# A block's rows through DRAM: one write in SBUF's order and a return by quadrant of S, and first lookups in two banks

## The chip, the core and the metric

The kernel runs on one core of one Trainium2 chip. TensorE multiplies matrices into PSUM, VectorE and ScalarE (ACT in the rows) read PSUM and SBUF, GpSimd (POOL) issues the gathers from the embedding tables, and SyncE (SP) issues all other transfers. They run by themselves and wait for one another on semaphores; 16 DMA engines move the data. The metric is the device time of one execution in microseconds.

## What is computed

A recommendation tower for a batch of 2048. Of 40 tables one row of 32 numbers each is looked up; each pair of the 40 rows is joined by a 32 x 32 matrix of its own to one number (780 pairs); these numbers and 16 dense inputs go through a small network.

```python
e = jnp.stack([tbl_0[ids[:, 0]], ..., tbl_39[ids[:, 39]]], axis=1)       # 2048 x 40 x 32
iidx, jidx = jnp.triu_indices(40, k=1)
z = jnp.einsum('bpd,pde,bpe->bp', e[:, iidx], bilinear_matrices, e[:, jidx])   # 2048 x 780
h = jnp.concatenate([z, dense_ctx], axis=1)
h = jnp.maximum(h @ W_top1 + b_top1, 0.0)      # 796 x 512
h = jnp.maximum(h @ W_top2 + b_top2, 0.0)      # 512 x 256
y = h @ W_top3
```

## The kernel before

**Chunks, blocks, steps.** The batch is worked in 8 chunks of 256. The 40 fields stand in 10 blocks of 4. A chunk has 55 steps (`GROUPS`), one for each pair of blocks n and m with m up to n; block n is first used at step n(n+1)/2 (`FIRST`: 0, 1, 3, 6, 10, 15, 21, 28, 36, 45). Chunk 0 and the last chunk have code of their own, the six between run in a loop of two.

**A step.** TensorE multiplies the rows of block n, as they lie in S, by columns of the weights W into one half of `t_ps` (`transform`, L445, three or four matmuls). VectorE multiplies this by the rows of block m in X (`multiply`, L678). TensorE sums the products of four steps at a time into `z_ps` (`sum_pairs`, L459, at steps 5, 9, 13 and so on). The network of the chunk before (38 products, `mlp_matmul`, L479) is dealt over the steps, up to two in one; in the last chunk its own network follows as well (L494, L531). A `transform` waits for the product two steps back.

**A block's rows.** Blocks 0 and 1 are small tables, looked up by matmuls with one-hot rows: VectorE or ScalarE builds the rows, `look_up` (L430) multiplies four times for a field, two fields share the bank `hot_ps`, and `mask` (L668) picks the right quarter into `picked`. Blocks 2 to 9 are gathered by GpSimd, 8 gathers a block, into a ring of four buffers E (L390); a buffer is free when the block four earlier is turned. `turn` (L418, L421) brings a block's rows into `turn_ps` with the embedding's numbers along the partitions. ScalarE keeps them in X (L564) and, rounded, as heads in HL (L567); VectorE subtracts to get the tails (`take_tails`, L653). HL is a ring of two.

**Into S by way of DRAM.** S wants, for each of the four fields of a block, heads and tails in quadrants of 32 partitions, twice: quadrants 0 and 2 hold heads, 1 and 3 tails. [...] In `load_s` SP waits for the tails, issues two writes (L287, heads and tails, each with the four fields outermost), waits until both have landed, waits until the block that had the slot of S is done, and issues one return (L295), whose source is read twice over for the two halves of S:

```python
for part in range(2):
    sp.dma_start(t_rows[n, part].rearrange("d a b -> a d b"), HL[:, ring, part, :].bitcast(F32)).then_inc(rows_out[ring], FULL)
sp.wait_ge(rows_out[ring], (turn_of(c, n) // HL_RING + 1) * 2 * FULL)
sp.dma_start(S[:, slot, :, :].rearrange("p a b -> p (a b)").bitcast(F32),
             t_rows[n].rearrange("h d a b -> (h d) (a b)").unsqueeze(0).broadcast_to([2, P // 2, PER * CHUNK])
             ).then_inc(s_in[slot], FULL)
```

**What sets the order.** SP's program is written out by hand, and what stands behind a wait on SP waits as well. In a middle chunk it is: two `qp` loads (ids for the lookups), `dense`, blocks 4, 5, 6, a `qp`, block 7, a `qp`, blocks 8 and 9, ids, blocks 0 to 3 of the next chunk, and the store of y. When a block is turned is set by three tables of steps: `TURN_STEP` for blocks 4 to 9 of a chunk, `FIRST_TURN_STEP` for chunk 0, and `NEXT_TURN_STEP` (blocks 0 to 3 of the next chunk, at steps 40, 49, 51, 53). In chunk 0 the weights come in 26 pieces through a ring of four; ScalarE rounds each (`split_heads`, L559) and VectorE takes its tails (`split_tails`, L648), four pieces before the steps and one at each of the first 22 steps. The slot of S for blocks 0 to 9 is 0, 1, 2, 3, 0, 1, 2, 0, 1, 3.

Of the kernel before, what the change touches and what calls it, by code (L numbers as in the profile page):

```python
# [10 lines left out]
P = 128  # L11
# [92 lines left out]
TURN_STEP = {4: 4, 5: 8, 6: 14, 7: 21, 8: 29, 9: 37}  # L104
# [56 lines left out]
def build_tower(nc, t_ids, t_hot_ids, t_hot, tables, t_m, t_w1, t_w2, t_cols, t_dense, t_ident, t_pick, t_out, t_qp, t_rows):  # L161
    with ExitStack() as ctx:
# [102 lines left out]
        def _(sp):  # L265
# [17 lines left out]
            def load_s(c, n):  # L283
                slot, ring = S_SLOT[n], n % HL_RING
                sp.wait_ge(tails, turn_of(c, n) + 1)
                for part in range(2):
                    sp.dma_start(t_rows[n, part].rearrange("d a b -> a d b"), HL[:, ring, part, :].bitcast(F32)).then_inc(rows_out[ring], FULL)  # L287
                sp.wait_ge(rows_out[ring], (turn_of(c, n) // HL_RING + 1) * 2 * FULL)
                if S_RANK[n]:
                    before = max(m for m in range(n) if S_SLOT[m] == slot)  # L290
                    sp.wait_ge(t_ready, c * NG + FIRST[before] + before + 1)
                elif c:
                    before = max(m for m in range(BLOCKS) if S_SLOT[m] == slot)
                    sp.wait_ge(t_ready, (c - 1) * NG + FIRST[before] + before + 1)
                sp.dma_start(S[:, slot, :, :].rearrange("p a b -> p (a b)").bitcast(F32),  # L295
                             t_rows[n].rearrange("h d a b -> (h d) (a b)").unsqueeze(0).broadcast_to([2, P // 2, PER * CHUNK])
                             ).then_inc(s_in[slot], FULL)
# [109 lines left out]
        def _(pe):  # L407
# [16 lines left out]
            def look_up(c, f, first=False):  # L424
                if f % 2 == 0 and not first:
                    pe.wait_ge(masked, mask_of(c, f // 2))
                pe.wait_ge(oh_built, look_up_of(c, f) + 1)
                terms = [(t, part) for t in range(QT) for part in range(2)]
                for t, part in terms:
                    last = pe.matmul(hot_ps[:, f % 2 * CHUNK:(f % 2 + 1) * CHUNK], T[:, f, t, part, :], oh[:, f % OH_RING, t, :],  # L430
                                     start=((t, part) == terms[0]), stop=((t, part) == terms[-1]))
                last.then_inc(oh_used, 1)

            def transform(c, g, par, first):
# [3 lines left out]
                if m == 0:  # L438
                    slot = S_SLOT[n]
                    pe.wait_ge(s_in[slot], (c * S_USES[slot] + S_RANK[n] + 1) * FULL)  # L440
# [59 lines left out]
            def chunk(c, par, first=False, last=False):  # L500
                for step in range(NG):
                    for ahead, n in turns_at(step, first, last):
                        turn(c + ahead, n)
                    if step in LOOK_UP_STEP and not last:
                        look_up(c + 1, LOOK_UP_STEP[step])
# [36 lines left out]
            for b in range(HOT):  # L542
                for f in range(b * PER, (b + 1) * PER):
                    look_up(0, f, first=(f == 0))
                turn(0, b, first=(b == 0))
# [9 lines left out]
        def _(act):  # L555
# [5 lines left out]
            def keep_turned(c, n, par, first=False):  # L561
# [3 lines left out]
                if not first:  # L565
                    act.wait_ge(rows_out[ring], (c * (BLOCKS // HL_RING) + n // HL_RING) * 2 * FULL)
# [62 lines left out]
            split_heads(1)  # L629
            act.wait_ge(cols_in, FULL)  # L630
            keep_turned(0, 0, 0, first=True)
            split_heads(2)
            keep_turned(0, 1, 0, first=True)
# [10 lines left out]
        def _(dve):  # L644
# [21 lines left out]
            def mask(c, k):  # L666
                dve.wait_ge(oh_used, look_up_of(c, 2 * k + 2))
                nc.vector.scalar_tensor_tensor(picked[:, k % 2 * 2:k % 2 * 2 + 2, :], qp[:, k % 2, 1, :, :], way_of,  # L668
                                               hot_ps[:, :].rearrange("p (f b) -> p f b", f=2), ALU.is_equal, ALU.mult
# [18 lines left out]
            def chunk(c, par, first=False, last=False):  # L688
                for g in range(NG):
# [5 lines left out]
                    if g in MASK_AFTER and not last:  # L695
                        mask(c + 1, MASK_AFTER[g])
# [13 lines left out]
            for k in range(2 * HOT):  # L710
                for f in (2 * k, 2 * k + 1):
                    build_first(f)
                mask(0, k)
                split_tails(k)
                if k % 2 == 1:
                    take_tails(0, k // 2, 0)
            take_tails(0, HOT, 0)
            chunk(0, 0, first=True)
# [81 lines left out]
```

## Time and profile before

| | us |
|---|---|
| time, median of 3 runs | 1554.91 (1550.36 to 1556.45) |
| the profiled execution's own time | 1552.93 |
| its span, first to last instruction | 1550.7 |
| TensorE busy (matmuls) | 810.6 |
| VectorE busy | 594.7 |
| GpSimd busy | 498.6 |
| ScalarE busy | 207.7 |

The mean granted clock of TensorE is 0.755 of full speed; the two levels that the rows show are 1.00 and 0.50, 2.4 and 1.2 GHz. Busy times are sums over the span: an engine that is busy half of the time need not have room, and one that is idle may be waiting for a transfer. In the chain of the work that ended last, each piece is what released the next one; times of instructions are their own durations, and the idle time before them stands in brackets with what ended it.

### The profile page before, as it was taken

The page shows a single profiled execution, that of the slowest core. Times are in us where ns is not written, and L with a number is a line of the kernel's source. Part 1 is how long each engine was busy: PE and PEld are TensorE (multiplying, and loading weights), DVE is VectorE, ACT ScalarE, POOL GpSimd, SP SyncE. Part 2 cuts the span into 40 slices and gives each one's busy share as a digit, 9 for nine tenths or more (in the row PEclk, how much of TensorE's full clock was granted, in tenths as well). Part 3 has the DMA queues.
Part 4 walks back from the last instruction along what each step waited for, and adds up shares of the span by engine and source line. Part 5 has one row for each costly group of instructions (what it writes and reads, how often), then busy time and mean ns, then how long its engine had stood idle before and what let it go on. Part 6 is the DMA issues. An engine that isn't in the chain of part 4 may idle for free.

```text
span 1550.7 us, 16405 instructions
## 1 busy us (share of the span) xinstructions
PE 810.6 (52%) x6160; PEld 560.2 (36%) x6160; DVE 594.7 (38%) x607; ACT 207.7 (13%) x460; POOL 498.6 (32%) x516
## 2 busy tenths in 40 slices
PE   2032525356563467545663475734675456635777
PEld 2021313234342344334442353423453344424554
DVE  4143534234351245323442243512454234432454
ACT  2021302002120022001020021200220011200100
POOL 7512322344233324333323442333243323234000
PEclk9975677677785678776786687866787767866889
DMA  4434321221111211121111211112111111111110
GB/s 144 133 104 134 115 71 44 60 68 54 48 59 54 69 54 49 56 68 54 54 48 59 66 55 45 58 56 70 56 47 57 63 55 54 48 60 55 48 37 13
DMA packets 61100, 98.55 MB, mean 64 GB/s; under 512 B 11864, under 2 KB 42336, under 8 KB 60896
## 3 DMA queue, kind: packets, MB, share of 16 engines
q1 hardware_dynamic: 44640, 89.07, 17.0%
q0 software_dynamic: 16384, 8.42, 3.6%
q8 instruction: 53, 0.87, 0.2%
q14 instruction: 23, 0.19, 0.0%
HBM read 76.40 MB, written 21.05 MB: 63 GB/s over the span
## 4 chain that ended last, share of the span: by engine, by line
DMA 66%; PE 15%; issue 9%; DVE 6%; SPq 3%; ACT 1%; DVEq 0%; ACTq 0%
DMA s_rows<-HL 31%; DMA S<-s_rows 29%; PE t_ps L445 5%; PE z_ps L459 5%; DMA out_y<-y 4%; PE mlp_ps L479 2%; DVE prod L678 2%; SPq L287 2%; DVE HL L653 1%; DMA stage<-in_m 1%; PE hot_ps L430 1%; DVE W L648 1%; DVE picked L668 1%; ACT HL L567 1%; PE turn_ps L421 1%
## 5 line engine op out<-in xcount | busy, mean ns | idle before, releaser
L678 DVE TENSOR_TENSOR prod<-t_ps,X 128x1024 f32<-128x1024 f32 (+1 forms) x440 | 506.3, 1172 | 827.0 <-PE t_ps L445 640.8
L390 POOL DMA_INDIRECT E<-in_tbl,idx x512 | 498.4, 974 | 929.5 <-PE turn_ps L421 756.3
L445 PE MATMUL t_ps<-S,W 128*128 128x256 f32 x1680 | 361.8, 353 | 705.4 <-DMA S<-s_rows 543.2
L445 PEld LDWEIGHTS t_ps<-S,W 128*128 128x128 f32 x1680 | 284.8, 236 | 796.9 <-issue 476.6
L459 PE MATMUL z_ps<-prod,picks 128*32 128x256 f32 x3360 | 254.8, 441 | 0.0
L459 PEld LDWEIGHTS z_ps<-prod,picks 128*32 128x32 f32 x3360 | 115.5, 124 | 112.1 <-issue 61.3
L479 PE MATMUL mlp_ps<-z,stage 128*128 128x256 f32 x392 | 149.2, 490 | 2.5 <-ACT h L587 2.4
L564 ACT ACTIVATE X<-turn_ps 128x256 f32<-128x256 f32 x80 | 30.6, 383 | 721.6 <-PE turn_ps L421 677.9
L479 PEld LDWEIGHTS mlp_ps<-z,stage 128*128 128x128 f32 x392 | 85.5, 255 | 11.1 <-ACT h L587 5.6
L430 PE MATMUL hot_ps<-oh,T 128*128 128x256 f32 x256 | 51.3, 330 | 27.1 <-DVE oh L662 21.1
L653 DVE TENSOR_TENSOR HL<-X,HL 128x256 fp32r<-128x256 f32 x80 | 33.9, 425 | 64.5 <-ACT HL L567 64.4
L430 PEld LDWEIGHTS hot_ps<-oh,T 128*128 128x128 f32 x256 | 39.8, 209 | 39.5 <-issue 29.6
L575 ACT ACTIVATE apart<-qp,cols 128x256 f16<-128x256 f16 x112 | 50.6, 501 | 1.0
L648 DVE TENSOR_TENSOR W<-stage,W 64x960 fp32r<-64x960 f32 x26 | 30.1, 1157 | 38.7 <-ACT W L559 38.0
L559 ACT ACTIVATE W<-stage 128x960 fp32r<-128x960 f32 x26 | 25.7, 1002 | 119.5 <-DMA stage<-in_m 119.4
L587 ACT ACTIVATE h<-mlp_ps,cols 128x256 f32<-128x256 f32 x28 | 13.3, 473 | 199.3 <-PE mlp_ps L479 199.3
L582 ACT ACTIVATE z<-z_ps 128x256 f32<-128x256 f32 x48 | 18.4, 384 | 144.7 <-PE z_ps L459 144.7
L479 PE MATMUL mlp_ps<-h,stage 128*128 128x256 f32 x112 | 36.5, 416 | 0.0
L578 ACT ACTIVATE oh<-apart 128x512 fp32r<-128x512 f16 x56 | 35.3, 630 | 1.8
L421 PE MATMUL turn_ps<-ident,E 128*128 128x128 f32 x128 | 33.1, 351 | 0.9 <-ACT HL L567 0.9
L567 ACT ACTIVATE HL<-turn_ps 128x256 fp32r<-128x256 f32 x80 | 30.3, 379 | 21.2 <-DMA s_rows<-HL 21.2
L421 PEld LDWEIGHTS turn_ps<-ident,E 128*128 128x128 f32 x128 | 21.6, 182 | 16.6 <-issue 13.4
(33 smaller groups left out, 130.0 us busy)
## 6 DMA issues: line engine op xcount, KB each, us to landing
S<-s_rows SPq DMA_DIRECT2D x80, 512.0 KB
s_rows<-HL SPq DMA_DIRECT2D x160, 128.0 KB
stage<-in_m SPq DMA_DIRECT2D x26, 480.0 KB, 15.1
E<-in_tbl,idx POOLq DMA_INDIRECT x512, 3.4
qp<-qp_rows SPq DMA_DIRECT2D x32, 256.0 KB, 3.4
stage<-in_w SPq DMA_DIRECT2D x1, 1792.0 KB, 8.7
z<-in_hot SPq DMA_DIRECT2D x1, 1024.0 KB, 5.3
dense<-in_dense SPq DMA_DIRECT2D x8, 128.0 KB, 3.7
```

What stands on the lines that cost most here:

```text
L390: pool.indirect_dma_start(out=E[:, e % E_RING, bt, s * EMB:(s + 1) * EMB], out_offset=None, in_=tables[f], in_offset=bass.IndirectOffsetOn ...
L421: last = pe.transpose(turn_ps[:, bt * P:(bt + 1) * P], E[:, e % E_RING, bt, :], ident[:, :])
L430: last = pe.matmul(hot_ps[:, f % 2 * CHUNK:(f % 2 + 1) * CHUNK], T[:, f, t, part, :], oh[:, f % OH_RING, t, :], start=((t, part) == terms[ ...
L445: last = pe.matmul(t_ps[:, (g + par) % 2, a, :], W[:, end - P:end], S[:, S_SLOT[n], a, :], start=True, stop=True)
L459: last = pe.matmul(z_ps[a * EMB:(a + 1) * EMB, 0:CHUNK], pick[:, EMB - PER - PER * k:2 * EMB - PER - PER * k], prod[:, g % PROD_RING, a, : ...
L479: last = pe.matmul(out, weights, x, start=(k == 0), stop=(k == MLP_DEPTH[n] - 1))
L567: nc.scalar.activation(HL[:, ring, 0, :], turn_ps[:, 0:CHUNK], ACT.Copy).then_inc(turn_free, 1)
L575: last = nc.scalar.activation(apart[:, t, :], qp[:, f // 2 % 2, 0, f % 2, :], ACT.Abs, bias=minus_q[:, t:t + 1])
L578: nc.scalar.activation(oh[:, f % OH_RING, :, :], apart[:, :, :], ACT.Relu, bias=1.0, scale=-1.0).then_inc(oh_built, 1)
L648: nc.vector.tensor_tensor(W[P // 2:P, part], raw[n % RAW_RING][P // 2:P, :], W[P // 2:P, part].bitcast(F32), ALU.subtract).then_inc(weight ...
L653: nc.vector.tensor_tensor(HL[:, n % HL_RING, 1, :], X[:, x_slot(n, par), :], HL[:, n % HL_RING, 0, :].bitcast(F32), ALU.subtract).then_inc ...
L678: nc.vector.tensor_tensor(prod[:, g % PROD_RING, 0:size, :], t_ps[:, (g + par) % 2, 0:size, :], X[:, x_slot(m, par), :].unsqueeze(1).broad ...
```

## The change

Five things change.

- The write. `s_rows` is laid out in DRAM as field, row, half, batch, so that a partition of HL, with heads and tails side by side, is one stretch of 2 KB; the two writes are one.
- The return. The one transfer over 128 partitions becomes four, one for each quadrant of S. Quadrants 0 and 2 read the heads and 1 and 3 the tails, in pieces of 1 KB. The waits count 16 for the write and 64 for the returns.
- `TURN_STEP`: blocks 4 to 9 turn one or two steps sooner in all chunks but the first.
- The first lookups, ahead of chunk 0, use `hot_ps` and `mlp_ps` by turns, so a pair of lookups waits for the mask of the pair before the last one.
- The splits of the first four pieces of W no longer stand between the lookups on VectorE. One stands before the tails of each of blocks 0, 1 and 2, the fourth behind these; ScalarE's `split_heads(1)` moves behind the first block's copies.

```diff
-TURN_STEP = {4: 4, 5: 8, 6: 14, 7: 21, 8: 29, 9: 37}
+TURN_STEP = {4: 3, 5: 7, 6: 12, 7: 19, 8: 27, 9: 36}
...
-                for part in range(2):
-                    sp.dma_start(t_rows[n, part].rearrange("d a b -> a d b"), HL[:, ring, part, :].bitcast(F32)).then_inc(rows_out[ring], FULL)
-                sp.wait_ge(rows_out[ring], (turn_of(c, n) // HL_RING + 1) * 2 * FULL)
+                sp.dma_start(t_rows[n].rearrange("a d h b -> (a d) (h b)"),
+                             HL[:, ring, :, :].rearrange("p h b -> p (h b)").bitcast(F32)).then_inc(rows_out[ring], FULL)
+                sp.wait_ge(rows_out[ring], (turn_of(c, n) // HL_RING + 1) * FULL)
...
-                sp.dma_start(S[:, slot, :, :].rearrange("p a b -> p (a b)").bitcast(F32),
-                             t_rows[n].rearrange("h d a b -> (h d) (a b)").unsqueeze(0).broadcast_to([2, P // 2, PER * CHUNK])
-                             ).then_inc(s_in[slot], FULL)
+                for quadrant in range(P // EMB):
+                    sp.dma_start(S[quadrant * EMB:(quadrant + 1) * EMB, slot, :, :].bitcast(F32),
+                                 t_rows[n, :, :, quadrant % 2].rearrange("a d b -> d a b")).then_inc(s_in[slot], FULL)
...
-            def look_up(c, f, first=False):
+            def look_up(c, f, bank, first=False):
+                k = f // 2
                 if f % 2 == 0 and not first:
-                    pe.wait_ge(masked, mask_of(c, f // 2))
+                    pe.wait_ge(masked, mask_of(c, k))
+                elif f % 2 == 0 and k >= 2:
+                    pe.wait_ge(masked, k - 1)
...
-                    look_up(0, f, first=(f == 0))
+                    look_up(0, f, hot_ps if f // 2 % 2 == 0 else mlp_ps, first=True)
...
-            split_heads(1)
             act.wait_ge(cols_in, FULL)
             keep_turned(0, 0, 0, first=True)
+            split_heads(1)
+            keep_turned(0, 1, 0, first=True)
             split_heads(2)
-            keep_turned(0, 1, 0, first=True)
...
-                mask(0, k)
-                split_tails(k)
+                mask(0, k, hot_ps if k % 2 == 0 else mlp_ps)
                 if k % 2 == 1:
+                    split_tails(k // 2)
                     take_tails(0, k // 2, 0)
+            split_tails(2)
             take_tails(0, HOT, 0)
+            split_tails(3)
...
-    rows = nc.dram_tensor("s_rows", (BLOCKS, 2, EMB, PER, CHUNK), F32, kind="Internal").ap()
+    rows = nc.dram_tensor("s_rows", (BLOCKS, PER, EMB, 2, CHUNK), F32, kind="Internal").ap()
```

The order of SP's transfers where chunk 0 loads the first layers' weights (`in_w1`, `in_w2`) and then block 7; the sizes are those of the side that the row lists, with the outermost first. Before:

```order
L273 DMA stage<-in_m 128x960
L281 DMA qp<-qp_rows 128x1024
L348 DMA stage<-in_w1 128x7x512
L349 DMA stage<-in_w2 128x4x256
L287 DMA s_rows<-HL 4x32x256 x2
L295 DMA S<-s_rows 128x1x1024
```

And now:

```order
L273 DMA stage<-in_m 128x960
L281 DMA qp<-qp_rows 128x1024
L348 DMA stage<-in_w1 128x7x512
L349 DMA stage<-in_w2 128x4x256
L286 DMA s_rows<-HL 128x512
L296 DMA S<-s_rows 32x4x256 x4
```

No transfer moves against another: two writes with four outermost become one with 128, and one return becomes four with 32.

VectorE ahead of chunk 0, from the first one-hot rows (`oh`) to the first block's tails (`HL<-X,HL`); `W<-stage,W` is a split. Before:

```order
L662 TENSOR_SCALAR oh<-qp,cols 128x256 x4
L668 SCALAR_TENSOR_TENSOR picked<-qp,cols,hot_ps 128x512
L648 TENSOR_TENSOR W<-stage,W 64x960
L662 TENSOR_SCALAR oh<-qp,cols 128x256 x4
L668 SCALAR_TENSOR_TENSOR picked<-qp,cols,hot_ps 128x512
L648 TENSOR_TENSOR W<-stage,W 64x960
L653 TENSOR_TENSOR HL<-X,HL 128x256
```

And now:

```order
L665 TENSOR_SCALAR oh<-qp,cols 128x256 x4
L671 SCALAR_TENSOR_TENSOR picked<-qp,cols,hot_ps 128x512
L665 TENSOR_SCALAR oh<-qp,cols 128x256 x4
L671 SCALAR_TENSOR_TENSOR picked<-qp,cols,mlp_ps 128x512
L651 TENSOR_TENSOR W<-stage,W 64x960
L656 TENSOR_TENSOR HL<-X,HL 128x256
```

The split between the first two pairs is gone, and the second pair's mask reads the other bank; it still stands behind the first pair's mask.

TensorE in the first middle chunk, from step 3 on (an ISA or REGISTER_ALU row is a wait's bookkeeping; `t_ps` rows are steps, `turn_ps` is block 4's turn). Before:

```order
L440 ISA
L445 MATMUL t_ps<-S,W 128x256 x4
L467 REGISTER_ALU
L479 MATMUL mlp_ps<-z,stage 128x256 x2
L413 ISA
L415 ISA
L421 MATMUL turn_ps<-ident,E 128x128 x2
```

And now:

```order
L413 ISA
L415 ISA
L421 MATMUL turn_ps<-ident,E 128x128 x2
L440 REGISTER_ALU
L443 ISA
L448 MATMUL t_ps<-S,W 128x256 x4
```

The turn of block 4, with its wait for the gather, stands before the transform of step 3 instead of behind it.

## Rows read from the trace of the kernel before

**Rows 1.** The page's part 4: the chain that ended last, by line.

```profile
DMA s_rows<-HL 31%; DMA S<-s_rows 29%; PE t_ps L445 5%; PE z_ps L459 5%; DMA out_y<-y 4%; PE mlp_ps L479 2%; DVE prod L678 2%; SPq L287 2%; DVE HL L653 1%; DMA stage<-in_m 1%; PE hot_ps L430 1%; DVE W L648 1%; DVE picked L668 1%; ACT HL L567 1%; PE turn_ps L421 1%
```

**Rows 2.** Waits of the whole run: total us, times, longest.

```profile
DVE prod L678 <- PE t_ps L445: 640.8, 147, 18.3
PE t_ps L445 <- DMA S<-s_rows: 543.2, 65, 16.4
```

**Rows 3.** Busy times in one steady chunk: stretch, length, engines (count), clock, DMA, GB/s.

```profile
688.25:869.46 181.21, 100.10 (x772) 69.48 (x771) 69.50 (x71) 24.05 (x57) 61.72 (x64) 0.74 0.19 56
```

**Rows 4.** Waits in the same stretch.

```profile
PE t_ps L445 <- DMA S<-s_rows: 75.6, 9, 12.0
```

**Rows 5.** Timeline of SP, one block: start, length, what was issued.

```profile
742.23 1.08 SPq L287 DMA_DIRECT2D s_rows<-HL  x2
747.67 0.55 SPq L295 DMA_DIRECT2D S<-s_rows  x1
```

**Rows 6.** The chain in order of time: start, us, what.

```profile
342.75 2.08 PE t_ps L445 x8
...
747.67 12.82 DMA S<-s_rows
...
1252.60 2.07 PE t_ps L445 x8
...
1412.63 2.04 PE t_ps L445 x8
```

**Rows 7.** Stretches with a return alone, and with the hot tables' load, columns as above.

```profile
1467.20:1478.60 11.40, 9.30 (x77) 6.19 (x69) 7.28 (x7) 1.71 (x4) 0.00 (x0) 1.00 0.13 47
2.60:7.40 4.80, 0.00 (x0) 0.00 (x0) 0.84 (x4) 0.00 (x0) 3.78 (x4) 1.00 0.79 260
```

**Rows 8.** The page's part 6, transfers: times issued, KB each, median us to landing.

```profile
qp<-qp_rows SPq DMA_DIRECT2D x32, 256.0 KB, 3.4
...
z<-in_hot SPq DMA_DIRECT2D x1, 1024.0 KB, 5.3
...
ident<-in_ident SPq DMA_DIRECT2D x1, 64.0 KB, 2.5
```

**Rows 9.** The page's part 3: SP's queue, packets, MB, share of 16 engines' span.

```profile
q1 hardware_dynamic: 44640, 89.07, 17.0%
```

**Rows 10.** The gathers of a steady chunk: duration ns, idle before them, landing.

```profile
L390 POOL DMA_INDIRECT E<-in_tbl,idx x64: 940/944/1163, 691.2 to 864.6; - x64
...
  issue: 17.4, 57
...
DMA to landing us min/median/max: 2.3/3.3/4.1
```

**Rows 11.** Stretches behind a wait, and two from burst to burst of sums.

```profile
760.54:764.68 4.14, 4.14 (x15) 3.20 (x15) 1.65 (x2) 0.66 (x2) 0.83 (x1) 0.50 0.01 2
...
1483.37:1489.94 6.57, 6.16 (x55) 4.09 (x54) 4.71 (x4) 0.00 (x0) 0.00 (x0) 1.00 0.14 44
812.86:818.92 6.06, 5.95 (x56) 3.66 (x55) 5.39 (x7) 1.82 (x6) 1.89 (x2) 1.00 0.22 77
```

**Rows 12.** Timeline of TensorE within the second of these stretches.

```profile
1487.28 0.74 PE L445 MATMUL t_ps<-S,W 128*128 128x256 f32 x4 [0.41 <-DVE prod L678]
```

**Rows 13.** Timeline of one block from its turn to its tails, and the next product.

```profile
689.77 0.63 PE L421 MATMUL turn_ps<-ident,E 128*128 128x128 f32 x2
...
691.13 0.42 DVE L653 TENSOR_TENSOR HL<-X,HL 128x256 fp32r<-128x256 f32 x1 [1.32 <-ACT HL L567]
...
691.47 1.22 DVE L678 TENSOR_TENSOR prod<-t_ps,X 128x1024 f32<-128x1024 f32 x1
```

**Rows 14.** Timeline of TensorE: the first two blocks of chunk 0.

```profile
42.24 1.01 PE L445 MATMUL t_ps<-S,W 128*128 128x256 f32 x3 [7.60 <-DMA S<-s_rows]
59.68 1.22 PE L445 MATMUL t_ps<-S,W 128*128 128x256 f32 x4 [16.43 <-DMA S<-s_rows]
```

**Rows 15.** Timeline of VectorE: a split between the first lookups.

```profile
16.49 1.16 DVE L648 TENSOR_TENSOR W<-stage,W 64x960 fp32r<-64x960 f32 x1
```

More of the change, by code:

```diff
@@ L429, in look_up @@
                 for t, part in terms:
-                    last = pe.matmul(hot_ps[:, f % 2 * CHUNK:(f % 2 + 1) * CHUNK], T[:, f, t, part, :], oh[:, f % OH_RING, t, :],
+                    last = pe.matmul(bank[:, f % 2 * CHUNK:(f % 2 + 1) * CHUNK], T[:, f, t, part, :], oh[:, f % OH_RING, t, :],
                                      start=((t, part) == terms[0]), stop=((t, part) == terms[-1]))
@@ L439, in transform @@
                     slot = S_SLOT[n]
-                    pe.wait_ge(s_in[slot], (c * S_USES[slot] + S_RANK[n] + 1) * FULL)
+                    pe.wait_ge(s_in[slot], (c * S_USES[slot] + S_RANK[n] + 1) * (P // EMB) * FULL)
                 if first:
@@ L504, in chunk @@
                     if step in LOOK_UP_STEP and not last:
-                        look_up(c + 1, LOOK_UP_STEP[step])
+                        look_up(c + 1, LOOK_UP_STEP[step], hot_ps)
                     transform(c, step, par, first)
@@ L565, in keep_turned @@
                 if not first:
-                    act.wait_ge(rows_out[ring], (c * (BLOCKS // HL_RING) + n // HL_RING) * 2 * FULL)
+                    act.wait_ge(rows_out[ring], (c * (BLOCKS // HL_RING) + n // HL_RING) * FULL)
                 nc.scalar.activation(HL[:, ring, 0, :], turn_ps[:, 0:CHUNK], ACT.Copy).then_inc(turn_free, 1)
@@ L664, in build_first, with mask @@
                 last.then_inc(oh_built, 1)
-            def mask(c, k):
+            def mask(c, k, bank):
                 dve.wait_ge(oh_used, look_up_of(c, 2 * k + 2))
                 nc.vector.scalar_tensor_tensor(picked[:, k % 2 * 2:k % 2 * 2 + 2, :], qp[:, k % 2, 1, :, :], way_of,
-                                               hot_ps[:, :].rearrange("p (f b) -> p f b", f=2), ALU.is_equal, ALU.mult
+                                               bank[:, :].rearrange("p (f b) -> p f b", f=2), ALU.is_equal, ALU.mult
                                                ).then_inc(masked, 1)
@@ L695, in chunk @@
                     if g in MASK_AFTER and not last:
-                        mask(c + 1, MASK_AFTER[g])
+                        mask(c + 1, MASK_AFTER[g], hot_ps)
                     if first:
```

## The prediction, made before the result was known

> **What bounds the kernel now.** I began with the chain that ended last. The reader is to see that two DMA groups, the write of a block's rows to DRAM and their return into S, fill 60% of it, and that no line of an engine has 6% [rows 1]. Next came the waits: TensorE stood 543 us for S, and VectorE 641 us for TensorE, so the others wait in a row behind S [rows 2]. Third, one steady chunk of 181 us: TensorE is busy 100 us, at a mean granted clock of 0.74, and VectorE 70 us [rows 3]; of TensorE's idle 81 us the nine waits for S are 75.6 [rows 4]. The stage is bound by a latency, and each load pays it.
>
> How long is one trip? Two writes are issued at 742.23, the return at 747.67, 5.4 us later [rows 5], and it takes 12.8 us more [rows 6]: 18.3 us. Why so long? During a return alone the DMA engines are 0.13 busy, which is 2 of 16, and move 47 GB/s; the load of the hot tables early on runs at 0.79 and 260 GB/s [rows 7]. That load is 1,024 KB and lands in 5.3 us, while the 512 KB of S need 12.8 [rows 6, 8]. The queue's total gives a price: 89.07 MB in 17.0% of 16 engines' 1,550.7 us (4,218 us) is 21 KB per us and engine [rows 9]. With 524 KB on two engines that is 12.4 us, about as measured. Two writes of 131 KB on four engines each would be 3.1 us and, with about 1.9 us until landing, 5.0, again close. So what fits is that the old return runs on two engines (its source begins with two copies) and the old writes on four (their target begins with four).
>
> **The change, part by part.**
>
> *Write.* One transfer of 262 KB, 128 rows on both sides. Over 16 engines: 16.4 KB each, 0.8 us, plus 1.9: 2.7 us. The bounds are 2.5 us (64 KB, `ident`) and 3.4 (256 KB, `qp`) [rows 8]; I take 2.7, between them. It removes one issue of about 0.54 us.
>
> *Return.* Four transfers of 131 KB, each 32 partitions by 4 pieces of 1 KB. Their outer size is 32 on both sides; the rows fit two and four engines for outer sizes of 2 and 4 and nearly all for 128 [rows 7], so I take 16: 8.2 KB each, 0.4 us. SP issues them about 0.54 us apart (the two writes took 1.08) [rows 5]; the last starts after 1.6 us and lands some 2.5 us later: 4.2. Bounds: 2.6 us, half of the 1,024 KB load, and 4 times 2.5 = 10 us if nothing overlaps [rows 8]. I take 4.2, since `qp` is issued in pairs and still lands after 3.4 us a transfer.
>
> So the trip is 2.8 + 4.2 = 7.0 us instead of 18.3, and SP is held 5.0 us a load (2.8 and four issues). Loads queue behind one another on SP; where the trip shrinks, so does the queue. Also behind the writes: `HL`'s buffers come free sooner.
>
> *Turns.* Six blocks turn one or two steps sooner, so their rows have 7 to 9 steps before the first use. The turn, ACT's two copies and the tails' subtraction go with it, beside the same work as before; cost nothing, unless a gather is late. A chunk's 64 gathers at 0.94 and 0.30 us are 80 us, and a gather lands in 3.3 us [rows 10]: below the period that follows, so GpSimd hides them, and 80 us a chunk is the floor that it sets.
>
> *Period without S.* Four steps at full clock, from one burst of sums to the next, take 6.57 us in the last chunk, with TensorE busy 6.16 of it, and 6.06 where three turns and two MLP products lie in it [rows 11]. What is not TensorE's own work there is a wait of 0.41 us for VectorE [rows 12]. A chunk has 55 steps, 13.75 such stretches: 83 to 90 us. Its 38 MLP products are nearly three a stretch, and eight lookups come on top, so I take 90. A check from the other side: 181.2 less 75.6 of waits is 105.6, and after each of nine waits some 4 us run at the half clock (0.50 from 760.54 to 764.68) [rows 3, 4, 11]; at full clock these are worth about 2 us each, so 88.
>
> What is late next? At the chunk's seam blocks 1, 2 and 3 turn at steps 49, 51 and 53 and go through SP one after another. From turn to tails it is 1.8 us [rows 13], so block 1 lands 8.8 us after step 49, block 2 at 13.8, block 3 at 18.8. At 1.65 us a step they are wanted after 11.5, 14.9 and 19.8. Block 4 follows `y`, two `qp` and `dense` (about 4 us of SP) and lands some 1 us after step 10 wants it. I put 4 us a chunk on this seam with its cooler clock: **94 us** instead of 182 (the step-10 transforms of chunks 1 and 6 lie 909.9 us apart, over five [rows 6]).
>
> *Chunk 0.* TensorE waits 7.6 us for the first S and 16.4 for the second [rows 14], and the pieces of W share the queue with those returns. The first lookups lose the splits of 1.16 us between them [rows 15]; two banks do not help by themselves, since the mask of a pair stands before the next pair's one-hots on VectorE, as before. The first transform, now at 42.2, comes at about 31 us (the trip's 11 us; of the splits ahead of the first tails one of two goes, 1.2, but the tails come right behind the other). Then 22 steps carry a product of 1.22 and a split of 1.16 us on VectorE [rows 13, 15], 53 us; 33 steps at 1.5 us are 50; the first four loads one after another, and the big weight load ahead of block 7, cost about 20. Chunk 0 ends near 154, and ten steps of chunk 1 with two MLP products each bring step 10 to 173, where it was 343 [rows 6].
>
> **The sum.** 173, then six periods of 94 (five were 182, the sixth 160), then the rest of the last chunk, 138 now (1,550.7 less 1,412.6 [rows 6]): without waits 11 stretches of 6.7, for it has two MLPs to do, and some 12 for the tail, 86. 173 + 564 + 86 = 823 us of span. The profiled execution had 1,552.93 us for a span of 1,550.7, 2 us more, and lies 0.1% under the median: **825 us**.
>
> **The rivals.**
> 1. *The four returns do not overlap.* Their fixed parts add up: 4 x 2.5 = 10 us instead of 4.2, a trip of 13. Blocks 5 to 9 have 8 or 9 steps, 13 to 15 us, less 1.8: at the edge. At the seam block 2 is 5 us late, blocks 3 and 4 follow, so about 12 us a chunk with cool stretches: 6 x 12 and 25 in chunk 0 and the last are 97, so 920. The pairs of `qp` speak against it. The Trainium skill, in "DMA: Bandwidth & Descriptors", section "Rules for kernel authors", says that transfers to disjoint partitions serialize and advises one over 128 partitions; by that the time is this rival's, 920. No row of before shows four such in flight.
> 2. *The write runs on one engine*, its target being one contiguous stretch: 262 KB at 21 KB a us are 12.5, with landing 14.4, and the trip 18.6: the old wait in a new place. SP would be held 16.6 us a load, about what it is now, so the time stays within a few per cent, 1,500 to 1,580. Against it: `ident` is contiguous on its DRAM side and lands in 2.5 us [rows 8].
> 3. *Slower: each return runs on one engine.* Four of 131 KB on the same engine are 25 us instead of 12.4, the trip 29 instead of 18.3. With nine waits a chunk 11 us longer the period is about 280, and the time 2,300. It decides at two engines: 12.4 us again, and the shorter write is all that is left.
>
> The same page, section "Why a DMA increments its semaphore by 16 and not by 1", gives the engines of a transfer as the largest number up to 16 that divides the outermost sizes of both sides. It would make them 2 and 4 before, as [rows 7] show for the return, and 16 in every new one; rivals 2 and 3 would need it to be wrong. No run of this case shows a new shape yet.
>
> 4. *The clock stays half* although TensorE is busy nine tenths: 6.16 us doubled are 12.3 a stretch, 170 a chunk, 1,420. Both rows of dense stretches say 1.00 [rows 11].
>
> **How the numbers follow.** Forecast 0.80, rival 1 0.10, rival 2 0.03, rival 3 0.03, rival 4 0.02, and 0.02 for a GpSimd floor below what I took. Forecast's own range: periods of 88 to 104 and chunk 0 of 160 to 195 give 160 + 528 + 82 = 770 and 195 + 624 + 95 = 914. With the upper end of rival 1 I set 765 to 925; the other three leave 0.08 outside, and errors of the terms another tenth. Half a per cent, 8 us, is about what a measurement of this kernel can tell. Faster by more 0.95, within it 0.02, slower 0.03.
>
> **What would show it.** Return's windows with a DMA share far above 0.13, and a landing of the last piece 4 to 5 us after its first issue; write to return 2.8 us. TensorE's wait for S under 8 us a chunk, its clock above 0.9, the chain made of TensorE and VectorE. Wrong it would be if a return still ran on two engines, or if the gathers' waits for turns vanished, for then GpSimd binds.

## The result

The changed kernel takes 819.06 us, the median of 4 runs (817.12 to 823.09), against 1,554.43 for the kernel before beside it: a ratio of 0.527 (95% interval 0.525 to 0.530). The forecast was 825 in a range of 765 to 925. The profiled execution took 817.12 us for a span of 814.9, so it stands 0.2% below the median; the spans below are of that execution.

The chain that ended last, by engine and by line (lines are those of the changed kernel; the transform is now L448, the sums L462, the product L681, the write L286 and the return L296):

```profile
PE 51%; DMA 20%; DVE 13%; issue 8%; SPq 7%; ACT 1%; DVEq 0%; ACTq 0%
PE t_ps L448 18%; PE z_ps L462 17%; DMA s_rows<-HL 11%; PE mlp_ps L482 8%; DVE prod L681 8%; SPq L296 6%; DMA S<-s_rows 4%; PE hot_ps L433 4%; DVE picked L671 2%; DMA stage<-in_m 2%; DVE W L651 2%; DMA out_y<-y 2%; SPq L281 1%; PE turn_ps L418 1%; PE mlp_ps L497 1%
```

The two transfers of S, 60% of the chain in [rows 1], are 15% of a chain about half as long. Next the waits, and one steady chunk (columns as in [rows 3]); the shorter stretch is one in which four returns are in flight:

```profile
DVE prod L681 <- PE t_ps L448: 108.8, 105, 7.6
...
PE t_ps L448 <- DMA S<-s_rows: 26.1, 13, 5.2
```

```profile
256.42:260.20 3.78, 3.67 (x35) 2.04 (x38) 3.74 (x6) 1.26 (x4) 2.82 (x3) 1.00 0.68 209
272.13:363.09 90.96, 81.20 (x755) 55.47 (x756) 67.54 (x70) 24.04 (x57) 61.36 (x66) 0.98 0.42 113
```

Against [rows 2 to 4] TensorE's waits for S fall from 543.2 to 26.1 us, VectorE's for TensorE from 640.8 to 108.8, and the chunk from 181 us to 91. TensorE's busy time in it falls from 100.1 to 81.2 with no work removed: the granted clock rises from 0.74 to 0.98. With returns in flight the DMA engines are 0.68 busy, not 0.13 [rows 7] (other transfers are among these). Neither sum of TensorE's waits for S holds the idle times in chunk 0 for which the profile names no releaser, 119.3 us before and 31.2 now; they are read below.

A trip is read from SP's timeline and, for the landing, from the chain:

```profile
31.75 0.33 SPq L286 DMA_DIRECT2D s_rows<-HL  x1
33.74 1.75 SPq L296 DMA_DIRECT2D S<-s_rows  x4
...
272.13 0.43 SPq L286 DMA_DIRECT2D s_rows<-HL  x1
276.56 1.76 SPq L296 DMA_DIRECT2D S<-s_rows  x4
...
367.65 3.10 SPq L296 DMA_DIRECT2D S<-s_rows  x4
```

```profile
253.91 2.49 DMA s_rows<-HL
...
277.89 3.06 DMA S<-s_rows
...
370.32 2.76 DMA S<-s_rows
```

The write lands after 2.0 to 2.5 us when nothing stands ahead of it. Behind the store of `y`, two `qp` and `dense` at a chunk's start it takes 3.9 to 4.9. The four returns are mostly issued 0.43 us apart. Where a transform waited for them, the last landed 2.6 to 4.0 us after its own issue, which is 4.1 to 5.4 after the first. So a trip is 6.1 us in the clear (block 1 of chunk 0, from its write at 31.75 to the transform at 37.88 below) and 8.3 to 10.1 at block 4 of chunks 1 to 6, where it was 18.3.

What is left of the waits stands at two places. TensorE's timeline, first in chunk 0, then at step 10 of chunks 1, 2, 6 and 7, the first transform of block 4 (in chunk 7 it has no wait):

```profile
37.88 1.23 PE L448 MATMUL t_ps<-S,W 128*128 128x256 f32 x4 [5.16 <-DMA S<-s_rows]
45.68 2.05 PE L448 MATMUL t_ps<-S,W 128*128 128x256 f32 x8 [5.51 <-issue]
60.67 1.19 PE L448 MATMUL t_ps<-S,W 128*128 128x256 f32 x4 [1.08 <-issue]
73.66 2.04 PE L448 MATMUL t_ps<-S,W 128*128 128x256 f32 x8 [5.14 <-issue]
89.47 2.05 PE L448 MATMUL t_ps<-S,W 128*128 128x256 f32 x8 [5.14 <-issue]
105.83 1.20 PE L448 MATMUL t_ps<-S,W 128*128 128x256 f32 x4 [5.57 <-issue]
126.93 2.05 PE L448 MATMUL t_ps<-S,W 128*128 128x256 f32 x8 [8.77 <-issue]
...
191.13 1.22 PE L448 MATMUL t_ps<-S,W 128*128 128x256 f32 x8 [1.80 <-DMA S<-s_rows]
281.00 1.22 PE L448 MATMUL t_ps<-S,W 128*128 128x256 f32 x8 [3.32 <-DMA S<-s_rows]
642.77 1.22 PE L448 MATMUL t_ps<-S,W 128*128 128x256 f32 x8 [2.57 <-DMA S<-s_rows]
730.74 1.22 PE L448 MATMUL t_ps<-S,W 128*128 128x256 f32 x8
```

The rows of chunk 0 with "issue" are the first transforms of blocks 2 to 7. The profile names no releaser for them, but each starts 2.3 to 3.2 us behind the last issue of its block's return, so I read them as waits for S; two experiments below bear this out. With the first row they are 36.4 us of idle time.

### The profile page after: what moved, and what is told of

It reads as the page before. It is cut to its first block, busy times and chain, and to the rows that moved or that the text cites. A ratio compares the mean times of both kernels' runs of the same rounds, so it can differ in the third digit from the quotient of the medians.

```text
span 814.9 us, 16564 instructions
## 1 busy us (share of the span) xinstructions
PE 683.0 (84%) x6160; PEld 469.8 (58%) x6160; DVE 587.6 (72%) x607; ACT 207.6 (25%) x460; POOL 494.8 (61%) x516
## 3 DMA queue, kind: packets, MB, share of 16 engines
q1 hardware_dynamic: 70720, 89.09, 34.7%
## 4 chain that ended last, share of the span: by engine, by line
PE 51%; DMA 20%; DVE 13%; issue 8%; SPq 7%; ACT 1%; DVEq 0%; ACTq 0%
PE t_ps L448 18%; PE z_ps L462 17%; DMA s_rows<-HL 11%; PE mlp_ps L482 8%; DVE prod L681 8%; SPq L296 6%; DMA S<-s_rows 4%; PE hot_ps L433 4%; DVE picked L671 2%; DMA stage<-in_m 2%; DVE W L651 2%; DMA out_y<-y 2%; SPq L281 1%; PE turn_ps L418 1%; PE mlp_ps L497 1%
## 5 line engine op out<-in xcount | busy, mean ns | idle before, releaser
L681 DVE TENSOR_TENSOR prod<-t_ps,X 128x1024 f32<-128x1024 f32 (+1 forms) x440 | 504.4, 1171 | 182.0 <-PE t_ps L448 108.8
L448 PE MATMUL t_ps<-S,W 128*128 128x256 f32 x1680 | 303.3, 310 | 100.6 <-DVE prod L681 37.4
L448 PEld LDWEIGHTS t_ps<-S,W 128*128 128x128 f32 x1680 | 233.3, 196 | 193.8 <-DVE prod L681 85.6
L462 PE MATMUL z_ps<-prod,picks 128*32 128x256 f32 x3360 | 223.5, 397 | 0.1
L462 PEld LDWEIGHTS z_ps<-prod,picks 128*32 128x32 f32 x3360 | 106.4, 112 | 88.2 <-issue 22.1
L482 PE MATMUL mlp_ps<-z,stage 128*128 128x256 f32 x392 | 112.7, 384 | 1.7 <-ACT h L590 1.1
L482 PEld LDWEIGHTS mlp_ps<-z,stage 128*128 128x128 f32 x392 | 63.2, 191 | 5.8 <-ACT h L590 3.7
L433 PE MATMUL hot_ps<-oh,T 128*128 128x256 f32 x240 | 46.9, 321 | 21.6 <-DVE oh L665 15.7
L433 PEld LDWEIGHTS hot_ps<-oh,T 128*128 128x128 f32 x240 | 35.5, 198 | 32.5 <-issue 25.0
L421 PE MATMUL turn_ps<-ident,E 128*128 128x128 f32 x128 | 26.6, 292 | 0.9 <-ACT HL L570 0.9
L671 DVE SCALAR_TENSOR_TENSOR picked<-qp,cols,hot_ps 128x512 f32<-128x512 f16 x30 | 22.2, 739 | 3.3 <-PE hot_ps L433 3.3
```

Source lines behind the costliest of these rows:

```text
L433: last = pe.matmul(bank[:, f % 2 * CHUNK:(f % 2 + 1) * CHUNK], T[:, f, t, part, :], oh[:, f % OH_RING, t, :], start=((t, part) == terms[0] ...
L448: last = pe.matmul(t_ps[:, (g + par) % 2, a, :], W[:, end - P:end], S[:, S_SLOT[n], a, :], start=True, stop=True)
L462: last = pe.matmul(z_ps[a * EMB:(a + 1) * EMB, 0:CHUNK], pick[:, EMB - PER - PER * k:2 * EMB - PER - PER * k], prod[:, g % PROD_RING, a, : ...
L482: last = pe.matmul(out, weights, x, start=(k == 0), stop=(k == MLP_DEPTH[n] - 1))
L681: nc.vector.tensor_tensor(prod[:, g % PROD_RING, 0:size, :], t_ps[:, (g + par) % 2, 0:size, :], X[:, x_slot(m, par), :].unsqueeze(1).broad ...
```

## Experiments: what the old trip was made of

The first four runs change one thing in the kernel before, which took 1,551.7 us beside them. Each is one execution.

**The return in two halves.** The same bytes in the same 4 KB pieces, and the old writes; only the source no longer begins with two copies.

```diff
-sp.dma_start(S[:, slot, :, :]..., t_rows[n]....unsqueeze(0).broadcast_to([2, P // 2, PER * CHUNK]))...
+rows = t_rows[n].rearrange("h d a b -> (h d) (a b)")
+for first in range(0, P, P // 2):
+    sp.dma_start(S[first:first + P // 2, slot, :, :]..., rows)...
```

> The kernel before with one edit: the return is two transfers of 64 partitions instead of one whose source is doubled; the same bytes, the same 4 KB pieces, the same places. Theory A (the outermost size sets how many DMA engines a transfer runs on; 64 gives all 16): the trip falls from 18.3 to about 9 us and the time to 850 to 890 us. Rival B (what helped is the new layout with quadrants and 1 KB pieces, or the single write): the return keeps its 12 us and the time stays within 1,500 to 1,560.

Measured: 947.45 us.

```profile
425.42 1.15 SPq L287 DMA_DIRECT2D s_rows<-HL  x2
431.27 1.15 SPq L297 DMA_DIRECT2D S<-s_rows  x2
```

```profile
PE t_ps L446 <- DMA S<-s_rows: 101.7, 36, 10.7
```

So this one edit gives 604 of the 735 us. The time is 57 us above the upper end expected; the old writes still take 5.9 us at the seam, and TensorE still waits 101.7 us for S.

**The halves cut into 62 and 2 partitions.** Four transfers, the same bytes: this asks whether the number of transfers or their outer size did it.

```diff
+for first in range(0, P, P // 2):
+    for at, size in ((0, 62), (62, 2)):
+        sp.dma_start(S[first + at:first + at + size, slot, :, :]..., rows[at:at + size])...
```

> As the kernel with two halves, but each half is cut into 62 and 2 partitions: four transfers, as many as in the changed kernel. Theory A: 62 has only 2 as a common divisor up to 16, so two engines again, 31 rows of 4 KB each a transfer; returns of about 12 to 13 us, time back at 1,500 to 1,600. Rival C (what counts is that the return is cut into several transfers that run beside one another): about 870, as with the halves.

Measured: 1,563.63 us, the old time, with the old waits.

```profile
PE t_ps L447 <- DMA S<-s_rows: 551.8, 65, 16.9
```

Cutting does nothing; the size of the outer dimension decides. The DMA share while a return is in flight, first with the halves, then with 62 and 2 partitions (a few gathers run in both stretches):

```profile
773.00:775.50 2.50, 2.50 (x20) 2.29 (x18) 2.50 (x3) 0.00 (x0) 1.89 (x2) 1.00 0.86 223
```

```profile
776.50:787.00 10.50, 4.80 (x49) 2.83 (x47) 4.70 (x5) 0.86 (x2) 2.77 (x3) 0.97 0.18 55
```

By the Trainium skill, "DMA: Bandwidth & Descriptors", section "Why a DMA increments its semaphore by 16 and not by 1", a transfer runs on as many engines as the largest number up to 16 that divides the outermost sizes of both sides, which makes 16 of 64 and 2 of 62. Both runs agree, with shares of 0.86 and 0.18.

**The write alone**, in four transfers of 32 partitions, beside the old return.

```diff
-for part in range(2):
-    sp.dma_start(t_rows[n, part].rearrange("d a b -> a d b"), HL[:, ring, part, :]...)...
+for a in range(PER):
+    sp.dma_start(t_rows[n, :, :, a, :].rearrange("h d b -> d h b"), HL[a * EMB:(a + 1) * EMB, ring, :, :]...)...
```

> The kernel before with one edit: the writes are four transfers of 32 partitions in the old layout, on 16 engines by theory A, and the return stays the old one. If only the latency of a trip counts, 5.4 becomes about 4 us of 18.3: a gain of 1.4 us on nine waits a chunk, so 1,440 to 1,470. If the two DMA engines of the return are the bound (262 KB of return and 66 KB of writes each at 21 KB a us, 15.6 us a load, 156 of 182 us a chunk; now 13.3 a load), more: 1,330 to 1,420.

Measured: 1,396.3 us. SP at the seam of two chunks:

```profile
741.59 0.51 SPq L296 DMA_DIRECT2D S<-s_rows  x1
742.14 2.10 SPq L287 DMA_DIRECT2D s_rows<-HL  x4
755.50 0.51 SPq L296 DMA_DIRECT2D S<-s_rows  x1
...
769.09 0.51 SPq L296 DMA_DIRECT2D S<-s_rows  x1
```

Two returns come 13.9 and 13.6 us apart, about the 12.4 us that 524 KB cost on two engines, and the write issued at 742.14 isn't through before 755.50: I read that it stands behind the return on those two engines. The kernel before shows the same at its seam:

```profile
838.65 0.54 SPq L295 DMA_DIRECT2D S<-s_rows  x1
839.23 3.77 SPq L287 DMA_DIRECT2D s_rows<-HL  x2
854.26 0.54 SPq L295 DMA_DIRECT2D S<-s_rows  x1
```

The writes take 15.0 us instead of the 5.4 of [rows 5], and the two returns are 15.6 us apart. So in the kernel before, the trips did not only each pay a latency. Where they follow one another they were queued on the two engines, which one load held for some 15.5 us (12.4 for the return and 3.1 for the writes) of the 18.1 that a chunk had for each. The gain of 155 us is above the 82 to 112 that a shorter latency alone should give, and in the range of the second theory.

**The turns alone**, the new `TURN_STEP` in the kernel before.

```diff
-TURN_STEP = {4: 4, 5: 8, 6: 14, 7: 21, 8: 29, 9: 37}
+TURN_STEP = {4: 3, 5: 7, 6: 12, 7: 19, 8: 27, 9: 36}
```

> The kernel before with the new steps of the turns alone. If each trip is a latency, six blocks gain one or two steps (nine steps, 15 us a chunk): about 1,440 to 1,460. If the queue of loads on two engines is the bound, what is gained in the middle of a chunk is given back at its seam: 1,500 to 1,555.

Measured: 1,484.21 us, between the two ranges and deciding nothing between the theories. TensorE's waits for S go from 543.2 to 486.4. Return, write and turns alone are worth 604, 155 and 67 us, in sum 826 where all together give 735: they shorten the same waits.

## Experiments: what is left in the changed kernel

These start from the changed kernel; the kernel before took 1,550.8 us beside the first four, 1,550.3 beside the pieces, the MLP's weights and the 31 partitions, and 1,556.0 beside the last. To tell chunk 0 from the rest I split each span at the transform of step 9 of chunk 1, which TensorE's timeline shows in nearly every run in the same form (at 186.41 in the changed kernel). The time up to there is called chunk 0 below, and the last two columns are of the one profiled execution each:

| kernel | median us | ratio to before | step 9 of chunk 1 at | from there to the end |
|---|---|---|---|---|
| changed kernel | 819.06 | 0.525 to 0.530 | 186.41 | 628.5 |
| old turns | 825.22 | 0.529 to 0.533 | | |
| old start | 819.92 | 0.527 to 0.530 | 190.52 | 627.2 |
| other order at the seam | 799.64 | 0.514 to 0.517 | 185.06 | 612.3 |
| no trips from chunk 1 on | 798.24 | 0.514 to 0.516 | 182.72 | 612.0 |
| seam, pieces on ACT's queue, MLP's weights late | 800.29 | 0.514 to 0.517 | 183.28 | 615.4 |
| seam, MLP's weights late | 791.95 | 0.510 to 0.514 | 175.98 | 612.4 |
| seam, MLP's weights late, chunk 0's turns early | 790.94 | 0.507 to 0.510 | 172.50 | 612.8 |

**Old turns.** `TURN_STEP` as before, the rest as changed.

> The changed kernel with the turns of blocks 4 to 9 back at the steps of before (4, 8, 14, 21, 29, 37 for 3, 7, 12, 19, 27, 36). Theory: with a trip of 6 us the turns have room, and one or two steps later cost only where a row of S is then late: the chunk's block 4 waits 3.3 us for S in the changed kernel, and with its turn a step later some 3 to 4 us more, once a chunk; the later blocks have slack. 5 to 20 us more than the changed kernel, 824 to 839 us. Rival: the turns are what makes the trip fit, as in the run with the turns alone, where they gave 67 us: 860 us or more. Second rival: the order of SP's loads sets block 4 and the turn does not matter: 817 to 822 us.

Measured: 825.22 us; the two intervals touch. The transform of step 1 of chunk 1 (at 174.37 in the changed kernel, 170.39 here) stands 640.5 and 646.7 us from the end: 6 us more, in the first theory's range. But TensorE's waits for S from chunk 1 on are 19.9 us against 19.2, so the theory's reason is not where it comes from. From that step on the same matmuls keep TensorE busy for 591.2 us against 586.5, which is 4.7 of the 6 us, and over the span the granted clock is 0.962 against 0.969. Why it is lower is open. Turns that were worth 67 us alone are worth about 6 beside the short trip.

**Old start.** The first lookups in one bank, with the splits between them.

> The changed kernel with the start of before: the first lookups in one bank, and the tails of W split between the masks. Theory: this edit moves the first transform (31.7 us) by at most 6 us, the second bank's share of the eight first lookups, and step 10 of chunk 1 (191 us) by 0 to 4, since the rest of chunk 0 goes by the pieces of W and the loads behind them on SP: 819 to 823 us. Rival: the first transform's gain runs through to the end: 824 to 830 us, with step 10 of chunk 1 at 196 to 202 us.

Measured: 819.92 us. The first transform comes at 33.95 instead of 31.73, step 10 of chunk 1 at 195.00 instead of 191.13, and the end 2.8 us later in the profiled executions; the medians differ by less than their runs do. The theory holds: the edit is worth at most 4 us.

**Another order at the seam.** The wait at step 10 stood behind a write that took 4.4 us.

```diff
+                    for n in range(HOT + 2, 6):
+                        load_s(c, n)
+                    if c > 1:
+                        store_y(c - 2)
                     ... two load_qp, load_dense
-                    for n in range(HOT + 2, 7):
-                        load_s(c, n)
+                    load_s(c, 6)
...
-                if c > 0:
-                    store_y(c - 1)
+            store_y(CHUNKS - 2)
```

> The changed kernel with another order of SP's loads at a chunk's start: the trips of blocks 4 and 5 go ahead of the store of y, the two qp loads and dense, and y is stored one chunk later. Theory: block 4's wait of 3.3 us for S, whose write took 4.4 us instead of 2.0 to 2.5 behind those transfers, goes, in six or seven chunks: 797 to 812 us, PE's wait for the DMA of S under 8 us for the whole run outside of chunk 0. Rival: the period is set by PE and DVE in turn, and the wait's time is given back elsewhere (the turn of block 4 comes no earlier, or DVE is late): 814 to 822 us.

Measured: 799.64 us. TensorE's waits from the split on, in the changed kernel and in this one:

```profile
PE t_ps L448 <- DMA S<-s_rows: 21.0, 12, 3.3
```

```profile
PE t_ps L450 <- DMA S<-s_rows: 5.4, 7, 1.3
```

The wait fell by 15.6 us and the time from there to the end by 16.2: nothing took its place.

**No trips from chunk 1 on.** SP raises the semaphores instead, and S keeps the rows of chunk 0.

```diff
+                if c == 0:
                     sp.dma_start(t_rows[n]..., HL[:, ring, :, :]...)
+                else:
+                    sp.sem_inc(rows_out[ring], FULL)
...
+                if c:
+                    sp.sem_inc(s_in[slot], (P // EMB) * FULL)
-                for quadrant in range(P // EMB):
+                for quadrant in range(0 if c else P // EMB):
```

> The changed kernel, in which chunks 1 to 7 make no trip: in place of the write and the four returns SP raises the semaphores, and S keeps the rows of chunk 0, so that the sums of chunks 1 to 7 are of other data. It shows the period in which S costs no transfer. Theory: 86 to 88 us a chunk instead of 90.5, the wait of block 4 and no more: 790 to 803 us. By the prediction's own 90 us a chunk, in which S costs nothing: 812 to 819 us. Rival: transfers of S also hold back the gathers and qp loads, and PE's 81 us a chunk is what is left: 755 to 785 us.

Measured: 798.24 us, and 612.0 us behind the split. That is what the run before has with all its trips (612.3). So behind chunk 0 the new order hides every trip, and the contention of the rival (S's bytes slowing gathers and `qp`) costs nothing that shows in the time. In the changed kernel the trips still cost 16.5 us. From step 10 of chunk 1 to that of chunk 7 it takes 539.6 us in the changed kernel and 525.0 here (185.57 to 710.54), so 89.9 and 87.5 a chunk: a chunk's trips cost 2.4.

**Chunk 0: pieces of W from ACT's queue.** On the kernel with the new seam: `act.dma_start` of piece n + 3 behind the split of piece n, SP's loads of pieces from the fifth on gone, and the MLP's weights behind block 7's trip.

> The kernel with the other order at a chunk's start, and in chunk 0 two more changes: the pieces of W are issued from ACT's queue, where ACT splits them, instead of SP's, and the load of the MLP's weights goes behind the trip of block 7. Theory: the 18 us by which chunk 0 missed the prediction are trips of S that wait on SP behind the issue of pieces (SP stands 6 to 9 us in front of each group of five) and in the rings behind their bytes (write to return 4.5 us, 9.4 us behind the MLP's weights, against 2.0 alone). PE's idle time before the first transforms of blocks 2 to 7 in chunk 0, 5.5, 1.1, 5.1, 5.1, 5.6 and 8.8 us, falls to under 10 us in sum, and the whole to 775 to 788 us. Rival: chunk 0 is set by the split of W on DVE and ACT and by the pieces' bytes, whoever issues them: 793 to 803 us, as the same kernel without this.

Measured: 800.29 us; the theory falls as far as the issuing queue goes. TensorE's timeline in chunk 0:

```profile
62.26 1.19 PE L436 MATMUL t_ps<-S,W 128*128 128x256 f32 x4 [6.98 <-issue]
78.28 2.04 PE L436 MATMUL t_ps<-S,W 128*128 128x256 f32 x8 [6.16 <-issue]
96.39 2.05 PE L436 MATMUL t_ps<-S,W 128*128 128x256 f32 x8 [8.23 <-issue]
```

These are the first transforms of blocks 3, 4 and 5; most of the waits for S got longer, and chunk 0 is 7.3 us longer than in the next run, which differs in the pieces' queue alone. SP was free, but the returns of blocks 4 and 5 landed 5.9 and 5.5 us behind their last issue, where in the changed kernel it was 2.4 and 2.7. SP issues its pieces behind a block's returns; from ACT's queue they come at any time. I read this as the pieces' bytes in the returns' way; pieces are also asked for with one less in hand, and the run doesn't part the two.

**Chunk 0: the MLP's weights behind block 7's trip**, with the pieces on SP.

```diff
+            load_s(0, 7)
             sp.wait_ge(weights_split, PIECES)
             sp.dma_start(w1, ...)
             sp.dma_start(w2, ...)
...
-                load_s(c, 7)
+                if c > 0:
+                    load_s(c, 7)
```

> The kernel with the other order at a chunk's start, and the load of the MLP's weights (1.8 MB and 0.5 MB) behind the trip of block 7 in chunk 0 instead of ahead of it; the pieces stay on SP. Theory: the write of block 7, which took 9.4 us behind those bytes, takes 2 to 3, and the idle time of 8.8 us before the block's first transform falls to 2 or less: 791 to 795 us. Rival: what is gained there is lost at the first product of the MLP, which waits for its weights, or chunk 0 is set by DVE: 797 to 803 us.

Measured: 791.95 us, 9.1 us less in chunk 0 than with the new seam alone. Block 7's write takes 2.0 us instead of 9.3, and the idle time before its first transform 1.9 instead of 8.7. So that "issue" row was a wait for S behind 2.3 MB of weights.

**Chunk 0's turns two steps earlier**, on top of this. SP's groups of pieces are cut to match, and block 7's trip stands ahead of a `qp`.

```diff
-FIRST_TURN_STEP = {3: 2, 4: 7, 5: 12, 6: 17, 7: 23, 8: 30, 9: 38}
+FIRST_TURN_STEP = {3: 2, 4: 5, 5: 10, 6: 15, 7: 21, 8: 30, 9: 38}
```

> The kernel with the other order at a chunk's start and the MLP's weights behind block 7's trip, with one more change in chunk 0: the turns of blocks 4 to 7 two steps earlier (steps 5, 10, 15, 21 for 7, 12, 17, 23), and SP's groups of pieces cut to match. Theory: in chunk 0 a trip costs 7 to 8 us, not 6, since its write shares the rings with the pieces (4.0 to 5.1 us from write to return), and the turn leads by three steps of about 2.3 us: the first transforms of blocks 4, 5 and 6, which stand idle 3.8, 7.7 and 4.1 us, come two steps earlier for S and then wait for DVE: 8 to 12 us gained, 779 to 785 us. Rival: the pieces' traffic and the split on DVE and ACT set chunk 0, and what SP does for S takes from the pieces: 789 to 800 us.

Measured: 790.94 us; by the ratio 0.7% less than without it, and 3.5 us in chunk 0 instead of 8 to 12, so in the rival's range. TensorE's timeline and a steady chunk:

```profile
70.21 1.19 PE L452 MATMUL t_ps<-S,W 128*128 128x256 f32 x8
75.22 1.22 PE L452 MATMUL t_ps<-S,W 128*128 128x256 f32 x4 [3.82 <-DVE prod L685]
...
98.13 0.74 PE L452 MATMUL t_ps<-S,W 128*128 128x256 f32 x4 [1.60 <-DVE prod L685]
```

```profile
270.00:358.00 88.00, 81.57 (x763) 55.95 (x762) 67.06 (x69) 23.99 (x57) 61.92 (x66) 0.98 0.41 112
```

The first row is the first transform of block 4 (with the next one), the last is that of block 6, and block 5's, at 83.47, has no wait either. So the waits for S at these blocks are gone, which again shows what the "issue" rows were. In their place TensorE waits for VectorE, at step 12 (75.22) and others: VectorE has a product and a split to do in each of these steps, and waits itself for the heads of a piece (2.7 us ahead of the split at 72.42). TensorE's waits up to step 9 of chunk 1, first in the changed kernel, then here:

```profile
PE t_ps L448 <- issue: 31.2, 6, 8.8
PE t_ps L448 <- DVE prod L681: 19.7, 17, 7.3
PE t_ps L448 <- DMA S<-s_rows: 5.2, 1, 5.2
```

```profile
PE t_ps L452 <- DVE prod L685: 37.3, 25, 6.0
PE t_ps L452 <- DMA S<-s_rows: 5.0, 1, 5.0
PE t_ps L452 <- issue: 1.7, 1, 1.7
```

Against the changed kernel 29.7 us of waits for S are gone and 17.6 of waits for VectorE have come, and step 9 comes 13.9 us sooner. So the 36.4 us were never all S's: behind about half of them stood a wait for VectorE. Of the runs here this kernel is the fastest, at a ratio of 0.507 to 0.510. In a steady chunk TensorE is busy 81.6 of 88 us, at 0.98 of its clock.

**Rival 3, tried.** Each quadrant's return of the changed kernel cut into 31 partitions and 1, eight transfers a block.

```diff
+for at, size in ((0, 31), (31, 1)):
+    sp.dma_start(S[quadrant * EMB + at:quadrant * EMB + at + size, slot, :, :]...,
+                 t_rows[n, :, at:at + size, quadrant % 2]...)
```

> The changed kernel with each quadrant's return cut into 31 partitions and 1, eight transfers a block with the same bytes and pieces. If the size of the outermost dimension sets how many engines take a transfer, 31 goes to one engine, and the prediction's third rival comes to pass: 124 KB on one engine at the 21 KB/us of the old return 6 us, at the 10 KB/us of the changed kernel's smaller pieces 12 us; four such on one engine 24 to 50 us a block, 2,300 to 4,300 us, and if each of the four took another engine 900 to 1,300 us. Rival: the engines are shared out by bytes or by partitions however the sizes divide, and only four more issues of 0.43 us a block are added: 825 to 870 us.

(The 10 KB/us in this text was miscounted. The changed kernel's row reads "q1 hardware_dynamic: 70720, 89.09, 34.7%": 89.09 MB in 4,524 us of engine time, 19.7 KB/us, near the 21 of [rows 9] although the pieces are 1 KB and not 4.)

Measured: 2,142.94 us, one execution.

```profile
1048.29 0.43 SPq L286 DMA_DIRECT2D s_rows<-HL  x1
1054.54 17.89 SPq L297 DMA_DIRECT2D S<-s_rows  x8
1072.48 0.45 SPq L286 DMA_DIRECT2D s_rows<-HL  x1
1078.74 17.82 SPq L297 DMA_DIRECT2D S<-s_rows  x8
```

A load every 24.2 us, and SP held 17.9 us in issuing. Four more issues of 0.43 us would be 1.7, so four quadrants of 31 partitions stand one behind another in one queue. A load's 524 KB in 24.2 us are 21.7 KB per us, about the price of a single engine [rows 9]. The bytes and the pieces are those of the changed kernel: 31 in place of 32 costs 1,324 us.

## Why the prediction was right, and where its steps were off

*Bound.* "Bound by a latency, and each load pays it" was half of it. The trip of 18.3 us, its parts and the count of engines hold (the halves, the 62 partitions). But the loads also stood in one queue, that of the two engines, as the run with the write alone and the seam of the kernel before show (a load every 15.6 us there). The sum did not suffer, since the new trip removes both.

*Trip.* Forecast 2.8 us from write to return, 4.2 for the return, 7.0 in all; measured in the clear 2.0 to 2.5, 4.1 and 6.1, with up to 5.4 for a return beside other transfers. The issues are 0.43 us apart, not 0.54, and SP is held 3.7 to 4.2 us, not 5.0.

*Period.* Forecast 90 without S and 4 for the seam; measured 89.9 from step 10 to step 10 (730.74 less 191.13, over six), which is 87.5 and 2.4 by the run without trips. Both terms were some 2 us too high: 564 less 539.6 is 24 us too much. The mechanism named for the seam, block 4 late behind `y`, two `qp` and `dense`, is the one measured, and reordering removes it.

*Chunk 0.* The first transform was put at 31 and came at 31.7. Step 10 of chunk 1 was put at 173 and came at 191.1. The trips look like the failed term ("the first four loads one after another, and the big weight load ahead of block 7, cost about 20"), for TensorE stands idle 36.4 us ahead of the blocks' first transforms. I gave a wait to the first blocks and block 7 alone. In fact a trip in chunk 0 shares the DMA engines with the pieces of W: from block 2 on its write takes 4.6 to 5.1 us, and over 9 for blocks 3 and 7, and each of these blocks is late. But about half of this idle time hid waits for VectorE. The kernel with the early turns got rid of 29.7 us of it and was 13.9 us sooner; with the 6.7 that it has left, the trips cost the changed kernel some 21 us by this estimate, near the 20. So by the same estimate the term that was mis-sized most is the steps' own, 53 and 50 us, by some 15: with 6.7 us of waits for S, step 10 of chunk 1 still comes at 175.4, where the forecast with 20 had 173. That term has no wait of VectorE for the pieces of W, such as this one of the changed kernel:

```profile
52.55 1.16 DVE L651 TENSOR_TENSOR W<-stage,W 64x960 fp32r<-64x960 f32 x1 [6.64 <-ACT W L562]
```

*The end.* The last stretch was put at 86 us; 814.9 less 730.74 is 84.2. So the 825 came so near partly by luck: 18 us too little up to step 10 of chunk 1 against 24 and 2 too much behind it.

*What would show it.* All came but one: DMA share 0.68, the wait for S 4.3 us in the chunk quoted, clock 0.97 over the span. The chain is not of TensorE and VectorE alone (15% is still S, and SP's queue another 7). GpSimd does not bind: its gathers still wait for turns, 10.4 us in that chunk.

*Rivals.* 1 fell. Four returns in flight land 4.1 to 5.4 us after the first issue; had their fixed parts added up, it would be 10. The Trainium skill advises against two transfers to disjoint partition halves, since they serialize on the same 16 engines ("DMA: Bandwidth & Descriptors", section "Rules for kernel authors"). That would have spoken against this change, and the halves (947 us) as well as the quadrants came out far faster: here the single transfer did not have all engines. 2 fell: the contiguous write lands in 2.0 to 2.5 us. 3 did not come, but its mechanism is real, and its price was near: 2,300 forecast, 2,143 with 31 partitions. 4 fell: the clock is at 0.97.

## What to carry to other kernels

Look at the DMA share while one transfer runs alone: 2 of 16 engines is a matter of the transfer's outermost size, and mending that alone gave 604 of 735 us here. Price a mended transfer with what else stands in the queues at that place, for a trip of 6.1 us became 9 to 14 where weights were loading, and order SP's transfers by who waits for them. Turns placed earlier to cover a long trip are worth little once the trip is short: try such edits again, each alone, after the large one. And idle time ahead of one transfer is not what its mending gives: 29.7 us of such waits less gave 13.9, since other waits stood behind them.

## What I had not expected of the hardware

Transfers on one engine hold up the issuing queue itself: SP stood 17.9 us in eight issues of 31 and 1 partitions, where eight at 0.43 would be 3.4; in the kernel before, two writes behind a return took 3.8 us to issue instead of 1.1. Pieces of 1 KB in place of 4 KB hardly raised the queue's price per byte, 19.7 against 21 KB per us and engine over all that it moved. And in the one run that tried it, issuing from a second engine's queue gave no room: with the pieces on ACT's queue the trips of S in chunk 0 became slower.
